# Context values projected ahead of a feed-forward stage, and a six-curve decoding of 4-bit weights in whole tiles

## The edit

The decoding becomes six curves, each one ScalarE instruction over the whole tile: "a" and "b" are squares of the scaled and shifted code, "bend" an absolute value of it, "aa" the square of curve "a", and "b1" and "b0" squares of curve "b". VectorE joins them in six terms, each one instruction over 128x1536, the last of which multiplies by absmax. The buffers of the curves, of absmax and of the accumulator are single (codes and the decoded weights keep two), and the first unit has an order of curves of its own. All eight tiles of context values are projected ahead of the stage: the transposed context and the value weights are loaded first, before x, and the splits and the value projections are put between the steps of the quantised product and the decoding of the first unit. The pairs keep the keys alone, one tile later than before; the last key tile is projected after the stage and the last two are transposed there, among the key tiles of the own rows.

```diff
-NF4_LEAD = 0.003969766543852396
-NF4_FACTORS = [
-    (-0.035814158618450165, 0.01144565548747778), (-3.722414255142212, 0.013174708932638168),
-    (-0.4697154760360718, 0.1573619842529297), (-3.2984719276428223, 0.1701432317495346),
-    (-1.0957497358322144, 0.33853575587272644), (-2.6926143169403076, 0.37515297532081604),
-    (-1.9447404146194458, 0.3761288523674011)]
-NF = len(NF4_FACTORS)
+NF4_LEAD = 0.04431173950433731
+CURVES = {"a": (0.4937722086906433, -5.309763431549072), "b": (0.08440053462982178, -0.05798076465725899),
+          "aa": (0.038366686552762985, 1.9168097972869873), "bend": (-4.777763843536377, 31.831178665161133),
+          "b1": (2.26967453956604, -1.2204375267028809), "b0": (0.17016060650348663, -0.5538099408149719)}
+CURVE_ORDER = tuple(CURVES)
+FIRST_ORDER = ("a", "bend", "aa", "b", "b1", "b0")
+BEND_FLOOR, AA_FLOOR, B1_SHIFT, SUM_SHIFT, B1_FLOOR, LAST_SHIFT = (
+    29.719388961791992, 4.17850399017334, -4.134634017944336, -18.059783935546875, 1.2400245666503906, 17.505857467651367)
+NC = len(CURVES)
+TERMS = 6
...
-            def load_unit(i, b):
+            def load_codes(i, b):
                 u = 2 * i + b
-                wait_past(sp, squares_ready, NF * (u - 1))
+                wait_past(sp, curves_ready, NC * (u - 1))
+                sp.dma_start(code_buf[b], codes[bass.ds(u, 1), :, :].rearrange("a p n -> p (a n)")).then_inc(codes_loaded[b], 16)
+            def load_absmax(u):
+                wait_past(sp, terms_combined, TERMS * u)
                 row = bass.ds(u, 1)
-                sp.dma_start(code_buf[b], codes[row, :, :].rearrange("a p n -> p (a n)")).then_inc(codes_loaded[b], 16)
                 for half in range(2):
-                    sp.dma_start(absmax_buf[b][half * (P // 2):(half + 1) * (P // 2), :],
-                                 absmax[row, half, :].to_broadcast((P // 2, UNIT))).then_inc(absmax_loaded[b], 16)
+                    sp.dma_start(absmax_buf[half * (P // 2):(half + 1) * (P // 2), :],
+                                 absmax[row, half, :].to_broadcast((P // 2, UNIT))).then_inc(absmax_loaded, 16)
+            sp.dma_start(ctxT32, ctx_t.rearrange("(k p) n -> p k n", p=P)).then_inc(ctxT_loaded, 16)
+            sp.dma_start(wv32, wv.rearrange("(k p) n -> p k n", p=P)).then_inc(wv_loaded, 16)
             sp.dma_start(x_res, x.rearrange("(t p) n -> p t n", p=P)).then_inc(x_loaded, 16)
             for c in range(4):
                 sp.dma_start(quant_in[:, c:c + 1], quant[c:c + 1, :].to_broadcast((P, 1))).then_inc(quant_loaded, 16)
             for b in range(NB):
                 sp.dma_start(ctx32[:, b * KD:(b + 1) * KD, :], ctx[b * CTX:(b + 1) * CTX, :].rearrange("(t p) n -> p t n", p=P))\
                     .then_inc(ctx_loaded[b], 16)
-            load_unit(0, 0)
-            sp.dma_start(ctxT32, ctx_t.rearrange("(k p) n -> p k n", p=P)).then_inc(ctxT_loaded, 16)
-            sp.dma_start(wv32, wv.rearrange("(k p) n -> p k n", p=P)).then_inc(wv_loaded, 16)
+            load_codes(0, 0)
+            load_absmax(0)
             sp.dma_start(wk32, wk.rearrange("(k p) n -> p k n", p=P)).then_inc(wk_loaded, 16)
             sp.dma_start(norm_in[:, :], norms).then_inc(norms_loaded, 16)
             sp.dma_start(rw32[:, :, :], router_w.rearrange("(k p) e -> p k e", p=P)).then_inc(router_loaded, 16)
             sp.dma_start(iota_in[:, :], iota).then_inc(router_loaded, 16)
-            load_unit(0, 1)
+            load_codes(0, 1)
             with sp.Fori(1, ITER) as i:
                 for b in range(2):
-                    load_unit(i, b)
+                    load_absmax(2 * i + b - 1)
+                    load_codes(i, b)
+            load_absmax(UNITS - 1)
...
+            act.wait_ge(ctxT_loaded, 16)
+            for k in range(KD):
+                copy(ctxT[0][:, k, :], ctxT32[:, k, :], 1.0, ctxT_hi)
+            act.wait_ge(wv_loaded, 16)
+            for k in range(KD):
+                copy(w_v[0][:, k, :], wv32[:, k, :], WSCALE, wv_hi)
...
-            def squares(i, b, factors):
+            def curves(i, b, which):
                 u = 2 * i + b
-                for f in factors:
-                    if f == 0:
+                order = FIRST_ORDER if isinstance(u, int) and u == 0 else CURVE_ORDER
+                acc = accumulator(u)
+                source = {"a": code_buf[b], "b": code_buf[b], "bend": code_buf[b], "aa": a_buf, "b1": acc, "b0": acc}
+                target = {"a": a_buf, "b": acc, "bend": bend_buf, "aa": aa_buf, "b1": b1_buf, "b0": acc}
+                last_reader = {"a": 1, "aa": 2, "b": 3, "bend": 4, "b1": 5}
+                for j in which:
+                    name = order[j]
+                    if name == "a":
                         act.wait_ge(codes_loaded[b], 16 * (i + 1))
-                    wait_past(act, factors_applied, 2 * (NF * u + f - 1))
-                    nc.scalar.activation(square_buf[(NF * b + f) % 2], code_buf[b], ACT.Square, scale=0.25,
-                                         bias=factor_b[:, f:f + 1]).then_inc(squares_ready, 1)
+                    if name in last_reader and (not isinstance(u, int) or u > 0):
+                        act.wait_ge(terms_combined, TERMS * (u - 1) + last_reader[name])
+                    if name == "b" and isinstance(u, int) and u == 1:
+                        act.wait_ge(ln_transposed, KD)
+                    if name == "aa":
+                        act.wait_ge(curves_ready, NC * u + order.index("a") + 1)
+                    if name in ("b1", "b0"):
+                        act.wait_ge(curves_ready, NC * u + order.index("b") + 1)
+                    f = CURVE_ORDER.index(name)
+                    nc.scalar.activation(target[name], source[name], ACT.Abs if name == "bend" else ACT.Square, scale=CURVES[name][0],
+                                         bias=curve_b[:, f:f + 1]).then_inc(curves_ready, 1)
...
             def pair(i):
                 n = i if isinstance(i, int) else 2
                 if n > 0:
-                    squares(i, 0, range(0, 2))
+                    curves(i, 0, range(0, 3))
+                    activate_gate(2 * i - 1)
+                    curves(i, 0, range(3, NC))
+                    copy_keys(i - 1)
+                curves(i, 1, range(0, 2))
+                if n > 0:
                     norm_keys(i - 1)
-                    values_hi(i, ctx_values(0, i), (KV0, KV1))
-                    squares(i, 0, range(2, 4))
-                    activate_gate(2 * i - 1)
-                    squares(i, 0, range(4, 5))
+                curves(i, 1, range(2, 3))
+                activate_gate(2 * i)
+                curves(i, 1, range(3, 4))
+                if n > 0:
                     keys_hi(i - 1, ctx_keys(0, i - 1), (KV0, KV1))
-                    squares(i, 0, range(5, NF))
-                squares(i, 1, range(0, 3))
-                if n > 0:
-                    copy_keys(i)
-                squares(i, 1, range(3, 4))
-                activate_gate(2 * i)
-                squares(i, 1, range(4, NF))
-            act.wait_ge(consts_ready, 3 + NF)
-            squares(0, 0, range(0, 1))
+                curves(i, 1, range(4, NC))
+            values_hi(0, ctx_values(0, 0), VALUE_BANKS[0])
+            ctx_to_quants(1)
+            values_hi(1, ctx_values(0, 1), VALUE_BANKS[1])
+            act.wait_ge(consts_ready, 3 + NC)
...
+            for done in (ctxT_hi, ctxT_split, wv_hi, wv_split):
+                pe.wait_ge(done, KD)
+            for z in range(3):
+                if z == 2:
+                    pe.wait_ge(v_hi, 2)
+                    pe.wait_ge(v_split, 2)
+                project_values(z, ctx_rows(z), VALUE_BANKS[z])
+            pe.wait_ge(consts_ready, 5 + NC)
...
-                pe.wait_ge(factors_applied, 2 * NF * (u + 1))
+                pe.wait_ge(terms_combined, TERMS * (u + 1))
...
             def pair(i):
                 gate_up(2 * i, 0)
-                pe.wait_ge(k_copied, 2 * i + 2)
-                project_values(i + 1, ctx_rows(i + 1), (KV0, KV1), 0)
+                if not isinstance(i, int):
+                    pe.wait_ge(k_copied, 2 * i)
+                    transpose_keys(i - 1, (KV0, KV1))
                 down(2 * i, 0)
-                project_values(i + 1, ctx_rows(i + 1), (KV0, KV1), 1)
                 gate_up(2 * i + 1, 1)
-                pe.wait_ge(v_hi, 2 * i + 4)
-                pe.wait_ge(v_split, 2 * i + 4)
-                transpose_keys(i, (KV0, KV1))
+                if isinstance(i, int):
+                    for done in (v_hi, v_split):
+                        pe.wait_ge(done, 2 * CT)
+                    for done in (wk_hi, wk_split):
+                        pe.wait_ge(done, KD)
+                else:
+                    pe.wait_ge(k_hi, 2 * i)
+                    pe.wait_ge(k_split, 2 * i)
+                project_keys(i, ctx_rows(i))
                 down(2 * i + 1, 1)
-                pe.wait_ge(k_hi, 2 * i + 2)
-                pe.wait_ge(k_split, 2 * i + 2)
```

(208 more changed lines are left out.)

51 lines of the change are left out of this document (21 added, 30 removed).

## The computation

```python
x = x + L0_xattn(layernorm(x), ctx)      # quantised product with the context
x = x + L0_ffn(layernorm(x), ...)        # gate, up and down weights in 4-bit codes
x = x + L1_xattn(layernorm(x), ctx, Wq, Wk, Wv, Wo, ...)   # attention over context and own rows
x = x + L1_ffn(layernorm(x), ...)        # 4 shared and 16 routed experts

def dequant_nf4(q, absmax, shape):       # q: 0 to 15; one absmax for each block of 64
    w = NF4_CODE[q.reshape(-1)]          # 16 fixed values
    return (w.reshape(-1, 64) * absmax[:, None]).reshape(shape)
# L0_ffn: g, u = x @ Wg.T, x @ Wu.T;  h = silu(g) * u;  h @ Wd.T    with M = 1792 rows in Wg and Wu
# L1_xattn: k = ctx @ Wk, v = ctx @ Wv for 1024 context rows (2 x 512); keys are RMS-normed for each head
```

## Baseline

| | before |
|---|---|
| time, median of 3 runs (us) | 1054.78 (1054.49 to 1057.74) |
| profiled execution: time, span (us) | 1055.5, 1053.1 |
| TensorE busy | 924.0 us, 88% |
| VectorE busy | 831.1 us, 79% |
| ScalarE busy | 644.4 us, 61% |
| mean granted TensorE clock | 0.969 |
| decoding on ScalarE (L438) | 98 x 1572 ns |
| decoding on VectorE (L1054; L1045) | 196 x 952 ns; 28 x 951 ns |
| VectorE's first and last L1045 | start at 23.6 and 294.2 us |

### Profiler output for the unedited kernel

How to read it: one execution, slowest core, us unless ns; L and a number is a source line. 1 busy time by engine, 2 the same in 40 slices (tenths; PEclk the granted TensorE clock), 3 DMA queues, 4 the chain that set the end, 5 groups by cost and what they waited for, 6 DMA issues and landing times.

```text
span 1053.1 us, 14607 instructions
## 1 busy us (share of the span) xinstructions
PE 924.0 (88%) x4247; PEld 449.0 (43%) x4248; DVE 831.1 (79%) x1497; ACT 644.4 (61%) x910; POOL 216.8 (21%) x146
## 2 busy tenths in 40 slices
PE   1269998998897997899999999999999886899998
PEld 1134443443343454445454544545454433344443
DVE  6999999999986455587878788787878866777676
ACT  5458777777863556776667676767766842433331
POOL 0000000000000002544444444444444630000000
PEclk9679999999998998999999999999999998999999
DMA  7622423223210102977677766677568880223211
GB/s 261 219 60 60 120 60 105 74 73 106 60 33 7 61 1 31 192 130 157 138 153 155 148 126 157 130 163 145 120 114 160 189 221 8 91 91 114 95 30 40
DMA packets 221586, 115.83 MB, mean 110 GB/s; under 512 B 203632, under 2 KB 203632, under 8 KB 221552
## 3 DMA queue, kind: packets, MB, share of 16 engines
q1 hardware_dynamic: 221552, 115.41, 45.9%
HBM read 64.01 MB, written 1.05 MB: 62 GB/s over the span
## 4 chain that ended last, share of the span: by engine, by line
issue 62%; POOL 18%; PE 15%; DVE 3%; ACT 1%; DMA 0%; POOLq 0%; SPq 0%; DVEq 0%; ACTq 0%
POOL arena L406 18%; PE psum L662 15%; ACT arena L412 1%; DMA arena<-wo 0%; DVE arena L1368 0%; POOLq L405 0%; DVE arena L1289 0%; DVE bn L1020 0%; DVE arena L1374 0%; SPq L344 0%; DVE arena L1294 0%; DVE arena L1412 0%; DVE arena L1032 0%; DVE arena L1378 0%; ACT arena L644 0%
## 5 line engine op out<-in xcount | busy, mean ns | idle before, releaser
L662 PE MATMUL psum<-arena 128*128 128x512 f16 x2640 | 606.5, 383 | 65.8 <-DVE arena L1112 19.4
L662 PEld LDWEIGHTS psum<-arena 128*128 128x128 f16 (+1 forms) x2640 | 255.0, 98 | 388.9 <-issue 87.4
L406 POOL TENSOR_TENSOR arena<-arena 128x768 f16<-128x768 f32 x128 | 215.3, 1682 | 640.7 <-ACT arena L412 640.7
L412 ACT ACTIVATE arena<-arena 128x768 f16<-128x768 f32 (+2 forms) x212 | 193.0, 925 | 91.9 <-DVE arena L1374 68.8
L609 ACT ACTIVATE arena<-psum,neg_max,rq_now 128x768 f32<-128x768 f32 x128 | 126.7, 990 | 116.7 <-DVE neg_max L1271 114.2
L438 ACT ACTIVATE arena<-arena,factor_b 128x1536 f32<-128x1536 int32 x98 | 153.9, 1572 | 71.2 <-DVE arena L1054 69.4
L1054 DVE SCALAR_TENSOR_TENSOR arena<-arena 128x768 f32<-128x768 f32 x196 | 175.8, 952 | 1.7 <-ACT arena L438 1.2
L1262 DVE TENSOR_REDUCE row_max<-psum 128x1 f32<-128x768 f32 x128 | 122.1, 954 | 67.5 <-PE psum L865 67.3
L864 PE MATMUL psum<-arena 128*128 (+1 forms) x384 | 133.4, 383 | 2.7 <-ACT arena L609 2.6
L710 PE MATMUL psum<-arena 128*128 128x512 f32 x224 | 102.0, 609 | 11.6 <-DVE arena L1172 8.2
L412 ACT ACTIVATE arena<-psum 128x512 f32 (+3 forms) x126 | 71.5, 584 | 66.1 <-PE psum L662 45.3
(11 more groups left out here) (118 smaller groups left out, 600.5 us busy)
## 6 DMA issues: line engine op xcount, KB each, us to landing
arena<-experts SPq DMA_DIRECT2D x20, 768.0 KB, 4.4
arena<-codes SPq DMA_DIRECT2D x14, 768.0 KB, 5.0
arena<-absmax SPq DMA_DIRECT2D x28, 384.0 KB, 6.9
arena<-wq SPq DMA_DIRECT2D x8, 1024.0 KB, 6.1
arena<-wo SPq DMA_DIRECT2D x16, 512.0 KB, 4.7
arena<-ctx SPq DMA_DIRECT2D x2, 1024.0 KB, 11.6
arena<-ctx_t SPq DMA_DIRECT2D x1, 2048.0 KB, 17.5
arena<-wv SPq DMA_DIRECT2D x1, 2048.0 KB, 21.9
```

The costliest lines, as they stand in the source:

```text
L406: pool.tensor_tensor(lo, probs[n % 2], hi, ALU.subtract).then_inc(probs_split, 1)
L412: nc.scalar.activation(o, i, ACT.Copy, scale=scale).then_inc(done, 1)
L662: m = nc.tensor.matmul(o, lhs(a, k), rhs(b, k), start=first and n == 0, stop=last and n == total - 1)
```

## A guess before measuring

VectorE bounded the feed-forward stage before; the change would make it wait in a ring through TensorE and ScalarE. 1055 + 24 (pairs) + 2 (first odd unit) + 14 (front) + 3 (key tile) = 1098 us, range 1068 to 1122.

## On the chip

Slower: a run takes 4.7% more time than it did.

| | before | after |
|---|---|---|
| time, median (us) | 1054.63 (1053.59 to 1057.74, 4 runs) | 1105.65 (1097.79 to 1108.0, 4 runs) |
| profiled execution: time, span (us) | 1055.5, 1053.1 | 1097.79, 1095.8 |
| VectorE busy | 831.1 us | 781.4 us |
| ScalarE busy | 644.4 us | 622.3 us |
| mean granted TensorE clock | 0.969 | 0.959 |

The kernel became slower: ratio 1.0466, 95% interval 1.0407 to 1.0524. VectorE and ScalarE both have less to do than before, and the time still grew.

A forecast was written before the change was run, and what follows sets the result against it.

The forecast's parts named there:

- ring: Feed-forward stage: VectorE's first term waits through gate product, Silu and bend; about 6.0 us, 7.7 before odd units; pair 41 us.
- the front: Before the feed-forward stage: VectorE nearly full, 4 MB ahead of x, fourteen more evictions, less the shorter first unit; about 14 us.
- the end of the stage: After the feed-forward stage: one key tile's projection adds 3 us.
- The work: Feed-forward stage: six terms of about 1.78 us replace eight steps; VectorE's own work in a pair falls to some 28 us.
- The sum: Whole kernel: 1055 + 24 + 2 + 14 + 3 = 1098 us; slower 0.87.
- six pairs: Feed-forward stage: six pairs lose 4 us each, 24 us.
- the first odd unit: Feed-forward stage: the first odd unit loses 2 us.

## Looking back

### Why the prediction came out as it did

**The main cause.** The time rose from 1054.63 to 1105.65 us mainly because the order of the instructions on ScalarE and VectorE closed a ring through three engines: the last decoding term on VectorE, the gate product on TensorE, the Silu and the curve "bend" on ScalarE, the next unit's first term on VectorE. Ahead of the odd units a second path is as long: the end of the key norm on VectorE, the key scalings, the curve "aa", the Silu and "bend" on ScalarE. VectorE waited 92.7 us for curves in and just ahead of the feed-forward stage, more than the 55.8 us of work that left it. With the Silu put behind the six curves, and the key copies and scalings behind curves and the key norm into the odd unit, with the same instructions and buffers, it waited 19.1 us and the kernel took 1035.97 us, 0.9747 of the kernel before. With the Silu alone moved the ratio to the kernel before was 1.0192, with the key work alone moved 1.0311, against 1.0466 for the change as it was. Of the 42.7 us between the two profiled executions the stage holds 23.3, the front 13.3 and the end of the stage 4.9.

**The ring and its size.** Forecast: about 6.0 us of waiting ahead of the even units and 7.7 us between the last term and the first ahead of the odd ones, a pair of 41 us in place of 37.05. Measured: 6.5 to 7.7 us ahead of the even units, 7.2 us from the last term of an even unit (ended at 201.06) to the first of the odd one (208.26), a mean pair of 41.6 us. The mechanism held. The even wait is longer than forecast because TensorE was not free when the last term ended: in the pair from 187.80 to 228.65 us the down product in front of the gate product took 5.82 us in place of 3.70 and held it for about 1 us. It came after TensorE had stood idle for 8.13 us, and the granted clock over it was 0.63; over the same product that took 3.70 us in this pair, behind an idle time of 1.18 us, it was 1.00. The granted clock of the whole stage was 0.88, against 0.97 before, a mix of its levels of 2.4 and 1.2 GHz. The Trainium skill, "TensorE: Matmul & The Clock Gate", section "HAM oscillation — how this bites in real kernels", describes a kernel in which TensorE's waits between groups of products bring its clock down, so that the next group starts at the lower level; this trace agrees (0.63 after the idle 8.13 us). In this kernel it is a consequence of the ring that lengthens the ring a little.

**The work.** Forecast: VectorE's own work in a pair falls to some 28 us, though the terms that the forecast adds up for it make 26.4. Measured: 26.30 us busy in a pair of 40.85, against 35.00 in 37.05 before; with the Silu and the key work both moved the pair took 29.81 us. The forecast was that the saving would be real and would not count, and it held: in the stage 55.8 us of work went, and 79 us of waiting came.

**In-order queues.** The whole argument rests on ScalarE taking its instructions strictly in the order written, so that a curve that needs nothing from the gate product still waits behind a Silu that does. The Trainium skill, "Perfetto Trace Analysis", section "Per-engine timelines", states that the queues of VectorE and ScalarE are strictly first in, first out. The trace agrees: ScalarE stood idle for 8.67 us in front of one Silu while "bend" of the next unit, whose inputs were there, came only after it.

**The front.** Forecast: 14 us, because VectorE would be nearly full there, 4 MB would go ahead of x and fourteen more evictions come in. Measured: 13.3 us (87.5 in place of 74.2). The size held, the account did not, so the match is in part luck. VectorE's work in the front rose by only 1.7 us (62.16 to 63.84): the evictions came in, but the shorter first unit and the key norm, which left the front, nearly pay for them. Its idle time rose by 11.6 us (12.0 to 23.7). Its first instruction starts at 9.29 us in place of 6.02, as ScalarE's first copy begins at 8.21 us, when the transposed context has landed; it waits 5.0 us for the value tiles' high parts, which ScalarE makes; and it waits 4.7 us ahead of the first pair for "bend", which ScalarE makes behind its last value tile (80.54), three curves and a Silu. VectorE never waited for x: it starts x's statistics at 18.94 us in place of 6.02, without a pause behind the splits of the transposed context and the value weights (9.3 us), which the order now puts first.

**The step that failed: the end of the stage.** Forecast: 3 us for the key tile projected after the stage. Measured: 4.9 us, for another reason. From the last term to the addition of the stage's result it is 16.65 us in place of 11.78, mainly because the projection of the key tile before (5.34 us) now stands on TensorE between the last up product and the last down product. The projection after the stage ran beside the layernorm and cost nothing: from that addition to the first attention score it is 82.3 us, and was 82.4.

**The sum.** Forecast 1098, measured 1105.65; the profiled execution took 1097.79. That this one lies so close is in part luck, as misses of opposite sign cancel. The forecast gave six pairs 4 us each and the first odd unit 2. In the trace five pairs lost 4.7 us each and the first odd unit 2.8, but the last pair gained 3, since no unit stands behind it to wait: 23.3 us in the stage in place of 26. The other three runs, at 1104.05 to 1108.0, had lower mean clocks (0.949 to 0.953 against 0.959). Where those microseconds lie in them is not shown, as they have no trace.

### What to carry to other kernels

Before counting the work that a change takes from the busiest engine, follow its first instruction of the next round back through the other engines' queues, in the order in which they are written: if the path meets the same engine's last instruction of this round, the time along that path is idle time of the engine in every round, whatever the busy shares say. In an in-order queue, an instruction that waits for a slow neighbour belongs behind all that the neighbour itself will be waiting for. And where two such waits lie in series, taking one away shows little; experiments that move each alone and then both tell how they stand.

### What the runs showed of the hardware that was not expected

One and the same projection of 24 f16 products of 128x512, the third of the value tiles in the front, took 5.34, 6.79, 7.03 and 8.25 us in the profiles of the changed kernel and of its three variants, whose fronts are alike. The granted clock over it was 1.00, 0.78, 0.76 and 0.64. TensorE had stood idle for 3.7, 3.1, 3.9 and 3.3 us ahead of it, so the length of that pause alone does not put the four in order. The pairs then began between 87.5 and 91.5 us. Runs of one kernel spread by about 1% (1097.79 to 1108.0, 1024.03 to 1036.98), and within each kernel the fastest run had the highest mean clock, or one level with it.

A term over a whole tile of 128x1536 took 1755 ns, and two halves of it back to back took 1.82 us in all in the kernel before, though each half lasts 952 ns by itself: the halves overlap. In a row nothing was left of the difference: two whole terms, the second of which needs the first's result, took 3.55 us from the first start to the last end, and four halves in a row took 3.55 us in the kernel before. So joining the halves was worth next to nothing, and the saving of the change is its smaller number of steps.
